# A four-layer graph network on one core: scatter and gather blocks that begin in the phase before, edge rows in runs of four, and the convolution's factors spread by TensorE

## The diff under test

- The first three blocks of MLP gathers are issued in the totals phase, and the ring of gathered blocks grows from 4 to 8.
- The first four scatter blocks of each node phase are staged and issued at the end of the edge phase before it; in the convolution these are blocks 88 to 85, ahead of 97 to 89.
- Blocks of edge rows lie in DRAM as four successive rows for each partition (`(p i)` in place of `(i p)`); the place of an edge is kept in a new table `place`.
- The fills of the node tables move: the MLP phase does both halves of `m1`, the message phases those of `m23`, the last edge phase none.
- The sort stores its flags in two parts (rows 0 to 95 and the rest), and joins the edge rows in eight parts.
- In the convolution the factor rows are split into three bf16 parts, and TensorE spreads each block's row by three products that add up in PSUM; the store and the broadcast loads of the factors go. `pre` has one PSUM buffer in place of two, and ScalarE writes `hid`.

```diff
 class Scatter:                                   # new; replaces stage_rows and scatter_rows
+    def begin(self, nc, pool):                   # at the end of the edge phase, behind its gathers
+        limit = pool.to_reg(N - 1)
+        for n in range(EARLY):                   # EARLY = 4, LATE = 9
+            self.scatter(nc, pool, limit, n)
+    def go_on(self, nc, pool):                   # in the node phase
+        for n in range(EARLY, NB):
+            self.scatter(nc, pool, limit, n)
...
+        for n in range(AHEAD, NB):               # edge_mlp_phase; AHEAD = 3 are issued in totals_phase
...
-    return dram[bass.ds(blk * (TB * P), TB * P), :].rearrange("(i p) c -> p i c", p=P)
+    return dram[bass.ds(blk * (TB * P), TB * P), :].rearrange("(p i) c -> p i c", p=P)
...
 def conv_phase(b, g, o, rows, table, out, early):
-                    load_row(sp, o.factors, factors, factors_in, blk, s)
...
+                def spread_factors(blk, q, turn):
+                    if had(blk, 1):
+                        hold(pe, msg_ready, blk, g.pe_tick)
+                    for k in range(3):
+                        ins = nc.tensor.matmul(factors[:, :], ident_b[:, blk:blk + 1].broadcast_to([NB, P]), fac_parts[:, k, :],
+                                               start=k == 0, stop=k == 2)
+                    ins.then_inc(factors_ready, 1)
...
-                straight((0, turn_pair), (1, first_product), (1, spread_flags), (3, second_product))
+                straight((0, turn_pair), (1, first_product), (1, spread_flags), (2, spread_factors), (3, second_product))
...
                 def messages(blk, q, turn):
                     s = q % 2
                     dve.wait_ge(hid_ready, blk + 1)
-                    dve.wait_ge(factors_in[s], 16 * (times(q, turn) + 1))
-                    if had(blk):
-                        dve.wait_ge(scanned, blk - 1)
-                    nc.vector.tensor_tensor(hid[:, s, :], pre[:, s, :], factors[:, s, :], ALU.mult).then_inc(msg_ready, 1)
+                    dve.wait_ge(factors_ready, blk + 1)
+                    nc.vector.tensor_tensor(hid[:, s, :], hid[:, s, :], factors[:, :], ALU.mult).then_inc(msg_ready, 1)
```

More of the change, by code:

```diff
@@ L759, in load_row, with totals_phase @@
                  .broadcast_to([ring.shape[0], TB * P])).then_inc(done[s], 16)
-def totals_phase(b, g, o, count, fills=()):
+def totals_phase(b, g, o, count, fills=(), first=None):
     nc = b.nc
@@ L803, in totals_phase, with _ @@
         with nc.Block() as block:
+            if first is not None:
+                @block.gpsimd
+                def _(pool):
+                    limit = pool.to_reg(EP - 1)
+                    for blk in range(AHEAD):
+                        first.gather(nc, limit, blk)
             @block.sync
@@ L939, in __init__, with gather, edge_mlp_phase @@
         self.put_rows = b.dram("deg_put_rows", [NB, wide])
-ROW_AT, PIECES_AT, GOT_AT = 12, 42, 55
+SLOTS, AHEAD = 8, 3
+class FirstGathers:
+    def __init__(self, b, rows, from_i, ctx):
+        self.rows, self.from_i = rows, from_i
+        self.got = b.sb("mlp_got", [P, SLOTS, TB, EROW], F32, ctx)
+        self.got_in = [b.sem(f"mlp_got_in{q}") for q in range(SLOTS)]
+    def gather(self, nc, limit, blk):
+        q = blk % SLOTS
+        for i in range(TB):
+            at = blk * TB + i
+            nc.gpsimd.indirect_dma_start(
+                self.got[:, q, i, :], None, self.rows[:, :], bass.IndirectOffsetOnAxis(ap=self.from_i[:, at:at + 1], axis=0),
+                bounds_check=limit, oob_is_err=False).then_inc(self.got_in[q], 16)
+ROW_AT, PIECES_AT, GOT_AT = 15, 45, 58
 NODE_STEP = 1550
-def edge_mlp_phase(b, g, o, rows, from_i, out, fill, od, table):
+def edge_mlp_phase(b, g, o, first, out, fills, od, table, early):
     nc = b.nc
     with ExitStack() as c:
-        got = b.sb("mlp_got", [P, 4, TB, EROW], F32, c)
+        got, got_in = first.got, first.got_in
         flags = b.sb("mlp_flags", [A, 2, TB * P], F32, c)
@@ L1013, in node_step @@
                         ).then_inc(t.got_in, 16)
-                for blk in range(NB):
-                    q = blk % 4
+                for blk in range(AHEAD, NB):
                     node_step(blk)
[L1018 to L1025, removed]
+                    if blk >= SLOTS:
+                        pool.wait_ge(turned_ready, blk - SLOTS + 1)
+                        pool.wait_ge(kept_ready, blk - SLOTS + 1)
+                    first.gather(nc, limit, blk)
                 pool.wait_ge(t.row_in, 16)
                 pool.wait_ge(t.got_in, 16)
-                for q in range(4):
-                    pool.wait_ge(got_in[q], 16 * TB * quads_seen(q))
+                early.begin(nc, pool)
             @block.sync
@@ L1039, in load @@
                     load_row(sp, o.inverse, inverse, rows_in, blk, s)
-                sp.wait_ge(t.put_ready, 1)
-                sp.dma_start(t.put_rows, t.put[:, :]).then_inc(t.put_stored, 16)
-                quads(sp, (0, load))
+                    if blk == 1:
+                        sp.wait_ge(t.put_ready, 1)
+                        sp.dma_start(t.put_rows, t.put[:, :]).then_inc(t.put_stored, 16)
+                straight((0, load))
                 sp.wait_ge(t.put_stored, 16)
+                for n in range(EARLY):
+                    sp.wait_ge(sent[n % 2], 16 * (n // 2 + 1))
+                    early.stage(sp, n)
                 sp.wait_ge(t.table_ready, 1)
                 sp.dma_start(table.rearrange("(p n) c -> p n c", p=ND_P), g.fill_nd[:, :, :]).then_inc(t.stored, 16)
+                for n in range(EARLY, EARLY + 2):
+                    sp.wait_ge(sent[n % 2], 16 * (n // 2 + 1))
+                    early.stage(sp, n)
                 sp.wait_ge(t.stored, 16)
@@ L1442, in _ @@
                 act.wait_ge(own.attr_in, 16 * 3)
-                for q in range(4):
-                    t, to = slice(q * QT, (q + 1) * QT), own.joined[:, q % 2]
+                for q in range(8):
+                    t, to = slice(q * (NT // 8), (q + 1) * (NT // 8)), own.joined[:, q % 2]
                     if q >= 2:
-                        act.wait_ge(joined_out[q % 2], 16)
+                        act.wait_ge(joined_out[q % 2], 16 * (q // 2))
                     nc.scalar.activation(to[:, :, A], own.key[:, t], ACT.Copy)
@@ L1464, in _ @@
                 act.wait_ge(same_ready, 1)
-                act.dma_start(o.flags[1:(NB - 1) * wide + 1].rearrange("(r n) -> r n", n=wide), same[0:NB - 1, :]
-                              ).then_inc(stored, 16)
+                for a, e in ((0, 96), (96, NB - 1)):
+                    act.dma_start(o.flags[a * wide + 1:e * wide + 1].rearrange("(r n) -> r n", n=wide), same[a:e, :]
+                                  ).then_inc(stored, 16)
                 act.dma_start(o.flags[(NB - 1) * wide + 1:EP].rearrange("(r n) -> r n", r=1), same[NB - 1:NB, 0:wide - 1]
@@ L1808, in _, with conv_phase @@
                 quads(dve, (0, messages), (1, scan), (2, finish))
-def conv_phase(b, g, o, rows, table, out):
+def conv_phase(b, g, o, rows, table, out, early):
     nc = b.nc
@@ L1825, in conv_phase @@
         ident_b = b.sb("conv_ident_b", [NB, NB], BF16, c)
-        factors = b.sb("conv_factors", [P, 2, TB * P], F32, c)
+        fac_parts = b.sb("conv_fac_parts", [NB, 3, TB * P], BF16, c)
+        fac_rest = b.sb("conv_fac_rest", [NB, 2, TB * P], F32, c)
         tot = b.sb("conv_tot", [P, 2, TB * P], F32, c)
@@ L1830, in conv_phase @@
         pt = b.ps("conv_pt", [P, 2, 512], F32, c)
-        pre = b.ps("conv_pre", [P, 2, 512], F32, c)
+        pre = b.ps("conv_pre", [P, 512], F32, c)
+        factors = b.ps("conv_factors", [P, 512], F32, c)
         res = b.ps("conv_res", [P, 2, 512], F32, c)
@@ L1838, in conv_phase @@
         flags_ready = b.sem("conv_flags_ready", c)
-        factors_in = [b.sem(f"conv_factors_in{s}", c) for s in range(2)]
+        factors_ready = b.sem("conv_factors_ready", c)
         x_in = [b.sem(f"conv_x_in{q}", c) for q in range(4)]
@@ L1885, in load @@
                     sp.dma_start(pair[:, q, :, D:W2], rows_of(rows, blk)).then_inc(x_in[q], 16)
-                def load_rows(blk, q, turn):
-                    s = q % 2
-                    if had(blk):
-                        hold(sp, msg_ready, blk - 1, g.sp_tick)
-                    load_row(sp, o.factors, factors, factors_in, blk, s)
-                quads(sp, (0, load), (1, load_rows))
+                quads(sp, (0, load))
+                for n in range(EARLY + 2):
+                    if n < EARLY:
+                        sp.wait_ge(sent[o.block_at(n) % 2], 16 * (o.block_at(n) // 2 + 1))
+                    else:
+                        for s in range(2):
+                            sp.wait_ge(sent[s], 16 * TURNS)
+                    early.stage(sp, n)
             @block.scalar
@@ L1965, in _ @@
                 dve.wait_ge(fac_turned, 1)
```

(106 more changed lines are left out.)

87 lines of the change are left out of this document (41 added, 46 removed).

## What the kernel has to compute

```python
edge_index = jnp.stack([src, dst])
# layer 0: edge attributes (32) summed, averaged and maximised by src, then a two-layer MLP
x = _layernorm(x + _L0_gnn_ref(x, edge_index, edge_attr_32, u, batch0, W1, b1, W2, b2))
# layer 1: two stacks of graph convolution, two steps, normalised by degrees of dst
x = _layernorm(x + _L1_gnn_ref(x, edge_index, edge_weight, init_weight, weight, root_weight, bias))
# layers 2 and 3: weighted sums over edges by src, then a product with a 64x64 matrix
x = _layernorm(x + _L2_gnn_ref(x, src, dst, edge_weight, W, b))
x = _layernorm(x + _L3_gnn_ref(x, src, dst, edge_weight, weight, bias))

def _propagate(out, row, col, norm, n):            # in layer 1
    msgs = out[:, row, :] * norm[None, :, None]
    return jax.vmap(lambda m: jax.ops.segment_sum(m, col, num_segments=n))(msgs)
# ... per step: out = relu(propagate(out @ W) + x @ root + bias); in the end the mean of both stacks
```

## The kernel as it stood

| what | number |
|---|---|
| busy: POOL, VectorE, TensorE, ScalarE | 3218.5, 2843.0, 2468.1, 871.8 us |
| POOL, first to last gather of the MLP phase | 290.91 to 828.98 us |
| POOL, scatters of the first node phase | 856.15 to 1378.85 us |
| POOL, gathers of the convolution | 1932.03 to about 2472 us |
| POOL, scatters of the second node phase begin; next phase's gathers begin | 2503.42; 3087.40 us |
| VectorE busy from 2500 to 3080 us | 508.65 us of 580 |
| granted TensorE clock, 1950 to 2500 us | 0.81, TensorE busy 326.00 us of 550 |
| convolution: messages, scan, the four parts of a finish | 0.68, 1.28, 1.12 us |
| DMA packets | 984375, of which 611332 under 512 B |

### One profiled run, no edit

One profiled execution on the slowest core, in us unless ns is written; L12 is line 12 of the kernel. 1 busy time (PEld: TensorE's weight loads), 2 busy tenths in 40 slices (PEclk: granted clock), 3 DMA queues, 4 the chain that ended last, 5 costly groups with the idle time before them and its releaser, 6 DMA issues. The chain is left out here.

```text
span 4719.2 us, 49161 instructions
## 1 busy us (share of the span) xinstructions
PE 2468.1 (52%) x8374; PEld 1606.5 (34%) x8374; DVE 2843.0 (60%) x5023; ACT 871.8 (18%) x2123; POOL 3218.5 (68%) x3177
## 2 busy tenths in 40 slices
PE   1148777455543333456565656645554554645554
PEld 0025455222221111244444444434443443422222
DVE  5879689344544444456567898944443665636566
ACT  1013333111110000122223333300000111112222
POOL 1047777677767777677766777467776777767775
PEclk9985555676765555677887777755555555566777
DMA  5525555566655655688887888657776899968887
GB/s 165 194 54 130 121 134 124 145 199 195 201 175 142 153 151 153 126 135 144 139 148 238 278 273 264 212 144 175 177 175 138 149 147 138 158 201 286 283 285 244
DMA packets 984375, 837.03 MB, mean 177 GB/s; under 512 B 611332, under 2 KB 777198, under 8 KB 983497
## 3 DMA queue, kind: packets, MB, share of 16 engines
q10 hardware_dynamic: 560330, 520.79, 34.8%
q0 software_dynamic: 101504, 110.91, 18.3%
q1 hardware_dynamic: 322428, 204.11, 16.3%
HBM read 452.12 MB, written 399.28 MB: 180 GB/s over the span
## 5 line engine op out<-in xcount | busy, mean ns | idle before, releaser
L1681 POOL DMA_INDIRECT p_got<-x,p_get x784 | 788.9, 1006 | 327.5 <-issue 218.5
L1023 POOL DMA_INDIRECT mlp_got<-e_rows,from_i x392 | 403.2, 1029 | 320.6 <-issue 316.4
L1735 PE MATMUL p_turned<-ident,p_msg 128*64 128x128 f32 x784 | 203.3, 415 | 582.9 <-DVE p_msg L1774 582.9
L2068 POOL DMA_INDIRECT m<-l_staged,S_put_i_table x392 | 405.4, 1034 | 145.3 <-issue 111.5
L2068 POOL DMA_INDIRECT m<-l_staged,D_put_i_table x392 | 400.7, 1022 | 150.5 <-issue 112.7
L1869 POOL DMA_INDIRECT conv_pair<-sums,conv_get x392 | 394.0, 1005 | 158.1 <-issue 114.3
L2068 POOL DMA_INDIRECT m<-t_staged,S_put_i_table x392 | 403.3, 1029 | 144.4 <-issue 108.5
L2493 POOL DMA_INDIRECT n_got<-sums,n_get x392 | 396.6, 1012 | 139.5 <-issue 117.0
L2174 PE MATMUL l_root_ps<-root,l_xt 128*128 128x256 f32 (+1 forms) x846 | 300.4, 523 | 209.9 <-DVE l_pre L2195 209.9
L1735 PEld LDWEIGHTS p_turned<-ident,p_msg 128*64 128x64 f32 x784 | 105.1, 158 | 630.2 <-issue 490.7
L2174 PEld LDWEIGHTS l_root_ps<-root,l_xt 128*128 128x128 f32 (+1 forms) x846 | 217.9, 272 | 296.1 <-issue 241.5
(11 more groups left out here) (411 smaller groups left out, 5953.8 us busy)
## 6 DMA issues: line engine op xcount, KB each, us to landing
m<-fill ACTq DMA_DIRECT2D x390, 256.0 KB
l_m<-m ACTq DMA_DIRECT2D x60, 832.0 KB
t_m<-m ACTq DMA_DIRECT2D x60, 832.0 KB
x<-l_row ACTq DMA_DIRECT2D x60, 442.0 KB
l_x<-x ACTq DMA_DIRECT2D x60, 442.0 KB
m<-fill_m SPq DMA_DIRECT2D x60, 429.0 KB
l_m<-m ACTq DMA_DIRECT2D x60, 429.0 KB
x<-l_row ACTq DMA_DIRECT2D x60, 429.0 KB
```

The lines of the kernel that those rows point to most:

```text
L1023: nc.gpsimd.indirect_dma_start(got[:, q, i, :], None, rows[:, :], bass.IndirectOffsetOnAxis(ap=from_i[:, at:at + 1], axis=0), bounds_check ...
L1681: nc.gpsimd.indirect_dma_start(got[:, q, i, :], None, table[:, :], bass.IndirectOffsetOnAxis(ap=get[:, at:at + 1], axis=0), bounds_check=l ...
L1735: ins = nc.tensor.transpose(turned[:, s, i * P:(i + 1) * P], msg[:, s, i, :], g.ident[:, :])
L2068: nc.gpsimd.indirect_dma_start(table[:, :], bass.IndirectOffsetOnAxis(ap=o.put_i[:, at:at + 1], axis=0), staged[:, s, i, :], None, bounds_ ...
```

## On the chip

Run time went up by 1.9%.

The kernel became slower: 4809.23 us median of three runs (4809.05 to 4821.28) against 4722.6 us, ratio 1.019 (95% interval 1.0163 to 1.0216). The profiled execution has a span of 4807.3 us, 88.1 us more than before.

The account below looks back on a forecast made before the run. POOL's issue of indirect gathers and scatters was taken to bound nearly everything, VectorE only the node phase behind the convolution. From 4723 us, 78 saved and 120 added in the convolution gave 4765 us, range 4685 to 4820.

Parts of the forecast that it names:

- the kernel gets slower through this chain: Convolution: scaling, flags, factor products, messages, scan and finish form one chain; kernel slower by over 0.2%, chance 0.60.
- a mean step of 6.75 us: Convolution: each block's step was put at 6.75 us, between 5.95 and 8.1, against 5.5 before.
- a convolution longer by 120 us: Convolution: 98 blocks were to need about 660 us instead of 540, 120 more.
- steps at both levels of TensorE's clock: Convolution: a step takes 5.95 us at the higher clock or 8.1 us at the lower.
- The strongest rival: Convolution: TensorE stays at the higher clock, 5.95 us steps, only 43 us lost, 4688 us; faster by over 0.2%: 0.30.
- the saving, forecast as 78 us: Whole kernel: shorter POOL pauses between phases, early gathers, longer runs and fewer packets together save about 78 us.
- two pauses of POOL: Between phases: waits of 26.2 and 25.2 us for the first staged block nearly vanish, some 50 us saved.
- early gathers: Totals phase: three gather blocks issued there save about 10 us.
- longer runs: DMA transfers: longer runs and fewer packets save perhaps 14 us.
- the node phase behind the convolution: VectorE bounds this phase, whose first chunk needs the convolution's last block; the 31.4 us pause ahead yields only 4 us.
- the 42 forecast: Whole kernel: the net loss from 78 us saved and 120 us added, 4765 us against 4723.
- the saved factor loads: Convolution: dropping the factor loads can't shorten the chain through TensorE and VectorE; no saving was counted for it.

## Review

### Why the direction was right and the size too small

**The main cause.** The new products make one chain of two engines that ran side by side before. In the timeline TensorE takes its matmuls in program order: in step k it turns block k, for which VectorE must have scaled block k, multiplies block k-1, spreads its flags, and only then spreads the factors of block k-2. VectorE, after it has scaled block k, needs just these factors for the messages of block k-2, and the scan and the finish stand behind them. So VectorE waited for the factors for 339.7 us in the 672.9 us of the convolution's gathers, which had taken 540.0 before. With nothing but the factor products moved ahead of the turning, that wait was 14.6 us, the gathers took 520.5 us and the kernel 4651.87 us; with the products behind the turning it took 4797.78 us in the same set of runs (one run, the staging of the last early scatters moved). With the products alone added to the old kernel the gathers took 674.1 us, and the kernel 122.1 us more than the old one timed with it. The loss is thus the place of the products in TensorE's order, not their number.

The Trainium skill, "TensorE: Matmul & The Clock Gate", section "Architectural detail: the array is 16× 32×32, not 1× 128×128", says that TensorE's queue can pull weight loads ahead of matmuls in flight and that VectorE's is strictly first in, first out. The trace agrees as to VectorE: it stood for 4.08 us before the messages, though the finish behind them needed of TensorE only a product of the step before.

**That the kernel gets slower through this chain** was forecast, and held. Its size was forecast as a mean step of 6.75 us and a convolution longer by 120 us. Measured were steps of 5.95 and 7.68 us by TensorE's clock, 6.87 us in the mean (672.9 / 98), and 132.9 us. This term came out 13 us too small.

**The clock.** The forecast counted on steps at both levels of TensorE's clock. The four turnings took 1.11 us where the step began at a granted clock of 0.50 (1.2 GHz), after a pause of 2.66 us, and 0.66 us at 1.00 (2.4 GHz), after one of 2.87 us; the mean over the convolution was 0.79, where it had been 0.80. The strongest rival, that TensorE with more work would stay at 2.4 GHz and the kernel come out at 4688 us, didn't come about.

**The step that failed is the saving, forecast as 78 us:** 50 from two pauses of POOL, 10 from early gathers, 14 from longer runs and 4 in the node phase behind the convolution. Outside the stretch of the convolution 48.0 us came in where 74 were forecast. The 4 us did not: from the convolution's first gather to the next message phase 136.1 us were lost, 3 more than its gathers explain. The saving was 26 us too large (74 - 48.0) and the loss 20 too small (136.1 against 120 - 4), which makes up the 46 us between the 42 forecast and the 88.1 by which the span grew.

- Four early scatter blocks were to remove two pauses, some 25 us each. The forecast took their staging as done in time and put the barrier behind them at nothing. At the end of the last edge phase their staging stood in the load queue behind all of that phase's flag loads, so POOL waited 12.6 us for it and then 9.5 us at the barrier: 22.1 us in place of the old pause of 25.2, a gain of 3.1 (the whole stretch from the last edge phase to the end became 9.7 us shorter). With the staging issued at block 11 the 12.6 us vanished and the next phase's scatters went on 11.1 us earlier.
- Between the MLP phase and its node phase the pause of 26.2 us became 1.0 and 11.2 us, so 14 us came in and not 25. The two pauses together gave 17 us and not 50. The early gathers made up for a part of it: the fourth block's gathers began at 285.14 us and not at 306.75, 21.6 us earlier where 10 were forecast, 12 instructions of 1.3 us and some 6 us by which the gathers of the MLP phase itself began earlier (285.14 against 290.91).
- Longer runs were to bring 14 us. The packets fell by 40%, but the first message phase took 526.25 us and not 526.33: there POOL's issue sets the pace, and faster transfers shorten nothing.

**How far the size holds.** The 88.1 us are those of the runs in which the old kernel took 4722.6 us. In the set in which the experiments ran the old kernel took 4762.14 us, and the changed one with the staging of its last early scatters moved 4797.78 us (one run). With the 11.1 us of that move added back the change would cost some 47 us there (an estimate), about the 42 forecast: the products alone cost 122.1 us, so the rest saved some 75. The two pauses gave half of their 50 us there too: 27.9 and 31.2 us in the old kernel with the products alone, 12.3 and 21.9 with all of the change and the products moved ahead. More came from the last edge phase itself. From its first gather to the end the old kernel with the products took 1125.1 us, where the old kernel had taken 1102.7 before; with all of the change outside the convolution it was 1095.4 and 1095.1 us. In the runs of the 88.1 us the DMA engines were busy for 0.87 of that phase's gathers before the change and for 0.54 after it. Why the old kernel was slower in the second set stays open.

**The loads.** The forecast said that the saved factor loads couldn't shorten the chain. That held, but the loads did hold up the old convolution, where VectorE waited 176.6 us for its row stores:

```profile
DVE conv_stage L2004 <- DMA conv_rows<-conv_stage: 176.6, 68, 8.1
```

Put back into the changed kernel, the loads made VectorE wait 196.5 us for these stores, and the kernel took 4699.28 us, 47 us more than with the products rightly placed. The Trainium skill, "DMA: Bandwidth & Descriptors", section "Issuing engines are not separate DMA queues", says that transfers issued from different engines run on the same 16 DMA engines and interleave. The runs agree: loads issued from one queue delayed stores issued from another, and the wait fell to 40.8 us when the loads went and the products, moved ahead, took their place.

### What to carry to other kernels

Where engines run a fixed order of stages with lags, place a new stage by what it waits for: put work for an older block ahead of the instruction that waits for the newest one, or its consumer inherits that wait and two engines take turns. Add up such a step across the engines, not engine by engine: in 672 us of the convolution TensorE was busy for 425.6 and VectorE for 306.8. And when work is moved into a phase's end, follow its own inputs through the queue in which they stand, for a pause that is filled late is only moved.

### What was not expected of the hardware

At the end of the last edge phase 9.5 us lie between the last early scatter's issue and the first scatter of the next phase, in the changed kernel (to 4273.60) as with its staging ahead (4253.01 to 4262.48), though in the changed kernel VectorE had done its last work at 4247.3 us, some 17 us before that issue ended. Behind the early scatters at the convolution's end the pause was 9.49 us in the kernel with the products moved ahead and 9.50 us in the one with the loads put back. Before the change, where no scatter stood at that place, the last row store of that phase was issued at 4153.53 us and the next phase's first load at 4156.82. What makes up the 9.5 us was not tried.

With 40% fewer packets in all, the packets of the software queue, 101504 before and after, took 13.3% of the DMA engines' time in place of 18.3%, while POOL's time for one gather stayed at 1.00 to 1.03 us.
